# Causal self-attention: both heads' scores on the two halves of TensorE's rows, one query tile at a time

## The diff under test

The high and low parts now lie in tiles of their own (`qh`, `ql`, `kh`, `kl`), head 0 on rows 0 to 63 and head 1 on rows 64 to 127. A score takes three products (low by high, high by low, high by high) with 64 rows each, the two heads' products issued in turn into `S[0]` and `S[1]`. The swap by DMA and `k2` are gone; the high and low parts are written by one instruction of 128 rows where there were two of 64. The order goes by query tile `t` in place of the 16 slots: `pt` holds two query tiles, and the values are weighed one query tile at a time (128 columns), right behind the next tile's transposes. The projection units are put at query tiles (`UNIT_AT`), values first. Sums, exponentials, transposes and evacuations stay as many as they were.

```diff
-PROJECT = {2: 0, 4: 1, 5: 2, 8: 3, 13: 4, 15: 5}
-KEYS1 = {0: [0], 1: [1], 4: [2, 3], 5: [4, 5], 6: [6], 7: [7]}
-KEYS0 = {8: [0], 9: [1], 12: [2], 13: [3]}
-SPREAD1, SPREAD0 = 1, 11
-RECIP1, RECIP0 = 0, 9
-NORM1, NORM0 = 7, 13
-
-
-def lookahead(s):
-
-    return (s + 2) // 16, (s + 2) % 16
+
+UNIT_AT = {1: 0, 2: 1, 4: 2, 5: 3, 6: 4, 7: 5}
 
 
...
-        qs = sb("qs", [P, 2, 2, L], F32R)
-        k1 = sb("k1", [P, 2, 2, L], F32R)
-        k2 = sb("k2", [P, 2, 2, L], F32R)
+
+        qh = sb("qh", [P, 2, L], F32R)
+        ql = sb("ql", [P, 2, L], F32R)
+        kh = sb("kh", [P, 2, L], F32R)
+        kl = sb("kl", [P, 2, L], F32R)
         v = sb("v", [P, 2, LT, P])
-        prob = sb("prob", [P, 4, L])
-
-        pt = [sb("pt0", [P, 2, 4, 512]), x2r[:, :, :].rearrange("p t n -> p (t n)")[:, 0:8192].rearrange("p (h j i) -> p h j i", h=2, j=8)]
-        nmax = sb("nmax", [P, 2])
+        prob = sb("prob", [P, 2, 2, L])
+        pt = sb("pt", [P, 2, 2, LT, P])
+        nmax = sb("nmax", [P, 2, 2])
...
-            def swap(par, count):
-
-                sp.wait_ge(lo_ready, count)
-                for h in range(2):
-                    for half in range(2):
-                        a, z = half * 64, 64 - half * 64
-                        sp.dma_start(k2[a:a + 64, par, h].bitcast(F32), k1[z:z + 64, par, h].bitcast(F32)).then_inc(k2_ready, 16)
-
...
-            def scores(n, par, s, fresh=False):
-                t, h = s // 2, s % 2
-                if s == 0:
-
-                    pe.wait_ge(lo_ready, 8 * n + 8)
-                    pe.wait_ge(k2_ready, 64 * n + 64)
-                if not (fresh and s < 2):
-                    pe.wait_ge(p_ready, 16 * n + s - 1)
-                width = (t + 1) * P
+            def scores(n, par, t, fresh=False):
+
+                if t == 0:
+                    pe.wait_ge(lo_ready, 4 * n + 2)
+                if t == 4:
+                    pe.wait_ge(lo_ready, 4 * n + 4)
+                if not (fresh and t < 2):
+                    pe.wait_ge(p_ready, 16 * n + (0 if t < 2 else 2 * t - 2 if t < 4 else 2 * t))
+                width, base = (t + 1) * P, (t % 2) * 512 if t < 4 else 0
                 for c in range((width + 511) // 512):
-
                     n_cols = max(min(width - 512 * c, 512), 256)
-                    cols = slice(512 * c, 512 * c + n_cols)
-                    q = qs[:, par, h, t * P:(t + 1) * P]
-                    pe.matmul(S[s % 2][:, cols], q, k2[:, par, h, cols], start=True, stop=False)
-                    mm = pe.matmul(S[s % 2][:, cols], q, k1[:, par, h, cols], start=False, stop=True)
-                pe.matmul(S[s % 2][:, t * P:(t + 1) * P], identb[:, :], maskb[:, :], start=False, stop=True,
-                          skip_group_check=True).then_inc(s_ready, 1)
-
-            def transposes(n, s, fresh=False):
-                t = s // 2
-                pe.wait_ge(p_ready, 16 * n + s + 1)
-                for bank in ([s % 2] if t < 4 else [0, 1]):
-                    use = s // 2 if s < 8 else s - 4
+                    at = slice(base + 512 * c, base + 512 * c + n_cols)
+                    keys = slice(512 * c, 512 * c + n_cols)
+                    for i, (q, k) in enumerate(((ql, kh), (qh, kl), (qh, kh))):
+                        for h in range(2):
+                            rows = slice(h * D, h * D + D)
+                            pe.matmul(S[h][:, at], q[rows, par, t * P:(t + 1) * P], k[rows, par, keys],
+                                      start=(i == 0), stop=(i == 2))
+                for h in range(2):
+                    pe.matmul(S[h][:, base + t * P:base + (t + 1) * P], identb[:, :], maskb[:, :], start=False, stop=True,
+                              skip_group_check=True).then_inc(s_ready, 1)
+
+            def transposes(n, t, h, fresh=False):
+                pe.wait_ge(p_ready, 16 * n + 2 * t + h + 1)
+                for bank in ([h] if t < 4 else [0, 1]):
+                    use = t if t < 4 else 2 * t + h - 4
                     if not (fresh and use == 0):
                         pe.wait_ge(pt_ready[bank], 12 * n + use)
                     j0 = 0 if t < 4 else 4 * bank
                     for j in range(j0, min(j0 + 4, t + 1)):
                         mm = pe.transpose(TP[bank][:, (j - j0) * P:(j - j0 + 1) * P],
-                                          prob[:, s % 4, j * P:(j + 1) * P], ident[:, :])
+                                          prob[:, t % 2, h, j * P:(j + 1) * P], ident[:, :])
                     mm.then_inc(tp_ready[bank], 1)
 
...
-            def weigh(n, par, c, keys, fresh=False):
-
-                if keys[0] == 0:
-                    for bank in range(2):
-                        pe.wait_ge(pt_ready[bank], 12 * n + (4 if c == 0 else 12))
-                    pe.wait_ge(v_ready, 2 * n + 2)
-                    if not fresh:
-                        pe.wait_ge(ob_ready, 2 * n + c)
-                for j in keys:
-                    i0 = max(0, j - 4 * c) * P
+            def weigh(n, par, t, fresh=False):
+                for bank in range(2):
+                    pe.wait_ge(pt_ready[bank], 12 * n + (t + 1 if t < 4 else 2 * t - 2))
+                if t % 4 == 0:
+                    pe.wait_ge(v_ready, 2 * n + 1 + t // 4)
+                    if not (fresh and t == 0):
+                        pe.wait_ge(ob_ready, 2 * n + t // 4)
+                cols = slice((t % 4) * P, (t % 4 + 1) * P)
+                for j in range(t + 1):
                     for h in range(2):
-                        mm = pe.matmul(OP[h * D:(h + 1) * D, i0:512], v[:, par, j, h * D:(h + 1) * D],
-                                       pt[c][:, h, j, i0:512], start=(j == 0), stop=(j == 4 * c + 3))
-                if keys[-1] == 4 * c + 3:
+                        mm = pe.matmul(OP[h * D:(h + 1) * D, cols], v[:, par, j, h * D:(h + 1) * D],
+                                       pt[:, t % 2, h, j, :], start=(j == 0), stop=(j == t))
+                if t % 4 == 3:
                     mm.then_inc(o_ready, 1)
 
-            for j in range(6):
-                project(0, 0, j, first=True)
+            for u in range(6):
+                project(0, 0, u, first=True)
             scores(0, 0, 0, fresh=True)
-            scores(0, 0, 1, fresh=True)
 
             def iteration(n, par, first, last):
-                for s in range(16):
-                    ahead, s2 = lookahead(s)
-                    if not (last and ahead):
-                        scores(n + ahead, (par + ahead) % 2, s2)
-                    transposes(n, s, fresh=first)
-                    if not first and s == SPREAD1:
+                for t in range(LT):
+                    if t > 0:
+                        transposes(n, t - 1, 1, fresh=first)
+                    elif not first:
+                        transposes(n - 1, LT - 1, 1)
+                    if t < 3:
+                        scores(n, par, t + 1, fresh=first)
+                    if t == 0 and not first:
                         spread(n - 1, 1 - par, 1)
-                    if not first and s in KEYS1:
-                        weigh(n - 1, 1 - par, 1, KEYS1[s])
-                    if not last and s in PROJECT:
-                        project(n + 1, 1 - par, PROJECT[s])
-                    if s == SPREAD0:
+                    if t == 4:
                         spread(n, par, 0, last)
-                    if s in KEYS0:
-                        weigh(n, par, 0, KEYS0[s], fresh=first)
+                        weigh(n, par, 2)
+                    if not last and t in UNIT_AT:
+                        project(n + 1, 1 - par, UNIT_AT[t])
+                    transposes(n, t, 0, fresh=first)
+                    if t == 0 and not first:
+                        weigh(n - 1, 1 - par, LT - 1)
+                    if t > 0 and t != 3:
+                        weigh(n, par, t - 1, fresh=first)
+                    if 3 <= t < LT - 1:
+                        scores(n, par, t + 1)
+                    if t == LT - 1 and not last:
+                        scores(n + 1, 1 - par, 0)
 
...
-            def high(k, par, j, first=False):
-
-                c = j % 2
-                bank = START[j] if first else PR
-                act.wait_ge(pr_ready, 6 * k + j + 1)
+            def high(k, par, u, first=False):
+                bank, i = START[u] if first else PR, u - 2
+                act.wait_ge(pr_ready, 6 * k + u + 1)
+                out = (kh if i % 2 == 0 else qh)[:, par, (i // 2) * 512:(i // 2 + 1) * 512]
+                act.activation(out, bank[:, :], ACT.Copy,
+                               scale=1.0 if i % 2 == 0 else D ** -0.5).then_inc(hi_ready, 1)
+
+            def expo(n, par, t):
+                base = (t % 2) * 512 if t < 4 else 0
                 for h in range(2):
-                    rows = slice(h * 64, h * 64 + 64)
-                    out = (k1 if j < 2 else qs)[rows, par, h, c * 512:(c + 1) * 512]
-                    act.activation(out, bank[rows, :], ACT.Copy,
```

(252 more changed lines are left out.)

## The computation

```python
qkv = inputs @ W_qkv                     # 256 -> 3 * 16 * 64
score = jnp.einsum('bihd,bjhd->bijh', q, k) / D ** 0.5
masked_score = score * mask + 1e+30 * (mask - 1.0)   # causal
wmat = jax.nn.softmax(masked_score, axis=2)
out = jnp.einsum('bijh,bjhd->bihd', wmat, v).reshape(b, l, H * D)
```

## The kernel as it stood

| what | before |
|---|---|
| median of 3 runs (lowest to highest) | 2150.03 us (2149.97 to 2151.24) |
| span of the profiled execution | 2148.3 us |
| PE busy | 1968.9 us, 92% |
| DVE busy | 1267.8 us, 59% |
| ACT busy | 999.6 us, 47% |
| window 904 to 1223 us of the span: PE, DVE, ACT busy | 309.18, 202.54, 191.97 of 319 us |
| granted TensorE clock in that window | 1.00 |
| exponentials (L399), mean | 740 ns |
| row maxima (L469), mean | 754 ns |
| DVE low parts of keys (L454), 64 rows x 512 | 689 ns |

### Its profile

The page is one execution under the profiler, slowest core; times in us unless marked ns, Lnnn a source line. Parts: engine busy times, 40 slices in busy tenths (PEclk is TensorE's granted clock), DMA queues, the critical chain, the costliest instruction groups (busy, mean ns, idle before and its releaser), DMA issues. The chain is left out here.

```text
span 2148.3 us, 34798 instructions
## 1 busy us (share of the span) xinstructions
PE 1968.9 (92%) x11274; PEld 1370.3 (64%) x11275; DVE 1267.8 (59%) x2375; ACT 999.6 (47%) x2063; POOL 388.1 (18%) x585
## 2 busy tenths in 40 slices
PE   6999999999999999999999998999999832999997
PEld 5766766666666666666666665666777621667665
DVE  5666666666666665666665664666667630455553
ACT  4656656655655655665565664243333310112211
POOL 0000010000010000001000000343434334233332
PEclk9999999999999999999999999999999966999999
DMA  7112121211221211211221111121111045401110
GB/s 228 43 38 62 48 56 45 60 41 37 68 61 37 68 41 37 68 46 51 57 53 37 47 51 69 49 81 68 50 49 49 1 185 211 129 28 34 33 32 17
DMA packets 84235, 132.49 MB, mean 62 GB/s; under 512 B 7592, under 2 KB 51959, under 8 KB 83928
## 3 DMA queue, kind: packets, MB, share of 16 engines
q1 hardware_dynamic: 78616, 112.79, 18.0%
q0 software_dynamic: 5280, 13.80, 2.0%
q10 hardware_dynamic: 288, 5.24, 0.6%
HBM read 67.68 MB, written 31.49 MB: 46 GB/s over the span
## 5 line engine op out<-in xcount | busy, mean ns | idle before, releaser
L399 ACT ACTIVATE prob<-S,nmax 128x640 f32<-128x640 f32 (+7 forms) x512 | 378.8, 740 | 271.4 <-DVE nmax L469 267.5
L469 DVE TENSOR_REDUCE nmax<-S 128x1 f32<-128x640 f32 (+7 forms) x512 | 383.6, 754 | 130.0 <-PE S L310 122.9
L322 PE MATMUL TP<-ident,prob 128*128 128x128 f32 x2304 | 343.6, 276 | 0.9 <-ACT x2r L408 0.7
L308 PE MATMUL S<-k,qs 128*128 128x512 f32 (+2 forms) x768 | 307.1, 400 | 34.6 <-ACT prob L399 31.2
L308 PEld LDWEIGHTS S<-k,qs 128*128 128x128 f32 x768 | 144.8, 189 | 184.4 <-ACT prob L399 91.2
L309 PE MATMUL S<-k,qs 128*128 128x512 f32 (+2 forms) x768 | 261.1, 348 | 0.0
L322 PEld LDWEIGHTS TP<-ident,prob 128*128 128x128 f32 x2304 | 247.3, 142 | 7.4 <-ACT prob L399 0.9
L218 POOL CAST wh<-wraw 128x256 fp32r<-128x256 f32 x62 | 26.1, 421 | 1113.8 <-DMA wraw<-in_attn_W_qkv 1113.8
L352 PE MATMUL OP<-x2r,v 128*64 128x512 f32 (+3 forms) x1024 | 220.0, 531 | 0.0
L408 ACT ACTIVATE x2r<-TP 128x512 f32<-128x512 f32 x256 | 152.6, 596 | 144.2 <-PE TP L322 144.2
L454 DVE SCALAR_TENSOR_TENSOR k<-PR,k 64x512 fp32r<-64x512 f32 x126 | 86.8, 689 | 139.2 <-ACT k L393 137.2
(11 more groups left out here) (177 smaller groups left out, 2878.5 us busy)
## 6 DMA issues: line engine op xcount, KB each, us to landing
k<-k SPq DMA_DIRECT2D x128, 256.0 KB, 4.3
attention_t<-ob SPq DMA_DIRECT2D x64, 256.0 KB, 2.0
ot<-attention_t SPq DMA_DIRECT2D x8, 2048.0 KB, 8.3
w<-in_ffn_W SPq DMA_DIRECT2D x16, 1024.0 KB, 9.9
wraw<-in_attn_W_qkv SPq DMA_DIRECT2D x64, 192.0 KB, 4.2
sorted_rows<-zero SPq DMA_DIRECT2D x1, 5148.0 KB, 19.4
x2r<-sorted_rows POOLq DMA_DIRECT2D x39, 132.0 KB, 2.4
xf<-in_xT SPq DMA_DIRECT2D x8, 512.0 KB, 3.8
```

What stands on the lines that cost most here:

```text
L308: pe.matmul(S[s % 2][:, cols], q, k2[:, par, h, cols], start=True, stop=False)
L322: mm = pe.transpose(TP[bank][:, (j - j0) * P:(j - j0 + 1) * P], prob[:, s % 4, j * P:(j + 1) * P], ident[:, :])
L399: act.activation(prob[:, s % 4, 0:(t + 1) * P], S[s % 2][:, 0:(t + 1) * P], ACT.Exp, bias=nmax[:, s % 2:s % 2 + 1], accum_out=sums[:, par, ...
L469: dve.tensor_reduce(nmax[:, s % 2:s % 2 + 1], S[s % 2][:, 0:(t + 1) * P], AX.X, ALU.max, negate=True).then_inc(max_ready, 1)
```

## Forecast, written ahead of the run

TensorE was taken to bound the kernel; cheaper score products and fewer weighing stretches, less changes of array form and added waits, made about 1 us less a pair, 32 us in all: 2118 us, range 2055 to 2200 us.

## Measured

Slower: a run takes 2.9% more time than it did.

The changed kernel takes 2213.98 us (2208.92 to 2215.8) against 2150.0 us: a ratio of 1.029, with a 95% interval of 1.0275 to 1.0304. It is 2.9% slower, where 2118 us was forecast, and lies outside the range of 2055 to 2200 us.

What follows compares the result with a forecast made beforehand.

Steps and rivals of the forecast that it cites:

- the list of waits: TensorE's waits: largest before, scores held back by an exponential, 6.6 us over about eight pairs; 0.2 us a pair added.
- 2.1 us less for the score products: Scores on TensorE: three products with heads side by side, 14,592 columns for 19,456, 6.6 us a pair for 8.7.
- the changes between whole and halved array: TensorE, between scores and weighing: about 0.15 us each beyond streaming; two ends on eight score stretches, 0.8 to 2.4 us more.
- the shorter lookahead: Between a tile's scores and first transposes: 2.1 to 2.6 us against 2.0 to 2.3 us other work; 0.2 us more waits.
- the sum: All predicted terms per pair of heads in the self-attention: about 1 us less a pair, 32 us in all.
- The strongest way to the other side: Scores: heads' products one after the other, 13.1 us a pair, 140 us more, about 2290 us; any slowdown over 0.2%: chance 0.34.
- 0.6 us less: Weighing on TensorE: ten stretches become eight, so fewer changes between whole and halved array, 0.6 us less a pair.

## Review

### Why the prediction was wrong

**The main cause: one bank, freed too late.** The kernel became slower because TensorE waited twice in each pair of heads for VectorE to read the bank of the weighed values. It holds four query tiles, and the next four are summed up in the same bank. Weighing right behind the transposes puts the last tile of one half and the first tile of the next half one query tile apart, and the normalisation between them stood in VectorE's order behind a projection's value copy or low part. The changed kernel waited 96.3 us there, the kernel before not at all. With VectorE's two normalisations put ahead of that instruction, and nothing else altered, the wait was 1.5 us and the kernel took 2091.08 us in place of 2213.98: that order alone cost 123 us and turned a gain into a loss. The kernel before weighed a half in pieces over the slots of the next tiles, with each normalisation one slot or more ahead of the bank's next use.

**The step that failed is the list of waits.** The prediction forecast 2118 us from about 1 us less a pair: 2.1 us less for the score products, the changes between whole and halved array, and one new wait, for the maximum and the exponential between a tile's scores and its transposes, at 0.2 us more. The wait on exponentials is 0.85 us a pair in the changed kernel, and 0.88 us with the two normalisations put ahead, where it was 0.95 us before: the shorter lookahead added no wait. The wait for the weighing's bank, 3.1 us a pair, was not in the sum, although the diff shows both ends of it: the weighing of tile 4 waits for the normalisation of tiles 0 to 3, and the order of VectorE puts that one behind the projection's low part. The sum looked at who feeds TensorE and not at who has to empty its bank. That VectorE and ScalarE have time to spare (busy 53% and 40%) did not help: at tile 5 VectorE itself sat idle 1.37 us, waiting for ScalarE's high part, with the normalisation next in its order. "PSUM — Partial Sum Buffer" of the Trainium skill, section "Engine vs sequencer instructions", calls VectorE's queue strictly first in, first out; the trace agrees, as the normalisation began right behind that low part (904.45 us, the low part at 903.85 and 0.69 us long), and not during the idle time ahead of it; put ahead in the order, it began at 900.67 us, 0.98 us before the weighing that needs its bank.

**The clock was not in the sum either.** Behind 15 of the 31 longer waits, of 1.84 to 1.91 us, the granted clock went from 1.00 to 0.50, from 2.4 to 1.2 GHz; a pair of score products of 512 columns then takes 0.43 us and not 0.23. Over 400 to 1300 us the granted clock is 0.98 in the changed kernel and 1.00 with the longer wait taken away. That run, with only the normalisation at tile 5 put ahead, took 2130.85 us, 81 us less, of which the wait accounts for 57 us. The other 24 us are the clock's: what the granted clock falls short of 1.00 in each window of 2 us (a window at 0.50 counts 1 us) adds up to 27 us over the self-attention of the changed kernel and to 2 us in that run. With only the shorter wait of 1.25 us taken away (2169.31 us) the clock stayed at 0.98, and none of the thirty waits of 1.25 us in the changed kernel had a fall behind it, so the falls of the steady pairs belong to the longer one. Why only some of the longer waits bring a fall, no run shows. The Trainium skill's "TensorE: Matmul & The Clock Gate", section "HAM oscillation — how this bites in real kernels", describes a like pattern for a kernel that waits for DMA: it falls to half clock at each wait. The trace agrees in part: here the wait is for VectorE, and the granted clock was 0.50 from 906 to 908 us, but it fell behind 15 of 31 such waits and not behind each.

**The gain that was forecast is there.** Two heads on the two halves of the rows do run side by side: a pair of products of 512 columns takes 0.23 us at full clock, as long as one product of 128 rows before. The strongest way to the other side, one head's products after the other's at 140 us more, did not come about. "TensorEngine Tiling (Array Packing)" of the Trainium skill, section "Key Properties", says that such tiles load and multiply in parallel and that a change of the tiling mode drains the array. The trace agrees with the first. For the second, two heads' matmuls of 128 columns of the weighing take 0.11 us, so sixteen of them stream for 0.88 us, and the first score product follows after 1.03 us (941.87 to 942.90 us): 0.15 us more, which is the price of a change that the sum had. With the two normalisations put ahead a pair takes 39.3 us against 40.4 before, 1.2 us less; the sum said about 1 us. That the total came out so well is in part luck. The sum had about 1.1 us less work on TensorE (2.1 and 0.6 us less, and 1.6 us more as the middle of its range for the changes of form) and 0.2 us more waits. Measured are 0.44 us less wait, 0.88 us a pair where the kernel before had 1.32 us (0.95 on exponentials and 0.37 on a low part of the keys and on a reciprocal), which leaves about 0.7 us for less work. What the products and the changes of form are worth one by one no run shows. The gain was outweighed by the wait that was missing and the clock behind it: 1.2 us gained and 3.9 us lost a pair.

**A smaller gain was left out.** The run with both normalisations put ahead (2091.08 us) is 57 us faster than the kernel before (2148.52 in the same comparison), but 31.5 pairs at 1.2 us make only 37 us. The other 20 us lie ahead of the first of the rows that mark the pairs: it stands at 51.8 us in the kernel before and at 29.9 us in that run, while from the last of them to the end both take about the same, 823 and 824 us. 5.5 us are the start: the first score began at 23.63 us in the kernel before, after a wait of 3.35 us for the swap of the keys by DMA, and at 18.11 us in the changed one. The rest was not taken apart by a run, and the row stands earlier in its pair in the new order; that a shorter lookahead has less to fill and to empty at the two ends is only argued.

### What to carry to other kernels

When work is moved closer to its producer, list for each buffer both the wait for its data and the wait for its release, and follow the release through the whole order of the engine that empties it, with all that this engine waits for ahead of it. VectorE, busy 53% of the span, still kept TensorE from a bank for 1.84 us at a time, because the instruction that frees it stood behind another in its order. The cure may be free: two lines of order on VectorE were worth 123 us, 5.6% of the changed kernel.

### What the runs showed that was not expected

- A wait of 1.84 us on TensorE inside steady work can be followed by more than 3 us at half clock (0.50 from 906 to 908 us, and 0.69 from 908 to 910), while waits of 1.25 us left the granted clock at 1.00 in the window from 400 to 1300 us. Not every wait of 1.84 us had a fall behind it (15 of 31 of the longer waits in one execution of the changed kernel, 10 of 31 in one with the shorter wait taken away): the twenty matmuls after it took 1.31 us at 129.71 us of the span and 2.40 us at 172.13.
- The 24 us that the clock took are two fifths of the 57 us of the wait that brought it down.
- 3840 matmuls more (15,114 for 11,274) with as many weight loads did not show as a cost by themselves in the weighing: 28 matmuls of 128 columns for the weighing of tile 6 take 1.68 us to the next start (919.96 to 921.64 us), which is 14 times 0.11 us and one change of the array's form.
